# Batched cross-attention with routed experts: LayerNorm of x applied to a feature-first copy from the host, the mean subtracted on GpSimd

### Which function is being tuned?

```python
x = x + tanh(g_xattn) * xattn(layernorm(x), ctx, ctx, Wq, bq, Wk, bk, Wv, bv, Wo, bo)   # x, ctx: 32 x 256 x 512 f32
x = x + tanh(g_ffn) * ffn(layernorm(x), gate_w, gate_b, w1, w2)                          # 32 experts, hidden 2048
# layernorm: (x - m) / sqrt(v + 1e-5), over the 512 features
# xattn: 16 heads of 32; q from layernorm(x), k and v from ctx; softmax over 256 keys; output projection
# ffn: softmax over the 256 tokens for each expert, top 8 tokens; each expert gets one merged row per batch,
#      w1, gelu, w2; its output is added back to the 8 tokens, by their probabilities
```

### What was edited?

For batches 1 to 31 the host gives x a second time, features first (xf). It is loaded into the place of the old xt. The rows as they were before go into the place of ctx (x_nat, shared in turn with the ctx of the next batch) and serve for mean and variance only. Mean and inverse deviation of the 256 tokens, 4 numbers per partition, are stored to DRAM and loaded back as one row of 512 numbers in every partition (rows). GpSimd subtracts the mean row from xf (centre, 2 operations of 128x512), VectorE multiplies by the inverse row (stretch), both in place; ScalarE casts the high half (high_half_x, one operation of 128x1024), VectorE makes the low half. The turns of x on TensorE and VectorE's LN and cast of it fall away. The high half of ctx is now also cast by ScalarE, in one operation, and ctx is loaded one step later. Batch 0 goes the old way.

```diff
+    xf_raw = xt[:].rearrange("p t n -> p (t n)").rearrange("p (k t) -> p k t", k=KC)
     xT = sh.over("xT", merged_at + TT * D, [P, 2, KC, T], F32R)
     ct = sh.over("ct", biases_at, [P, KC, T])
+    x_nat = ct[:].rearrange("p k t -> p (k t)").rearrange("p (t n) -> p t n", t=TT)
...
+    x_one = x2T_own[:, 1, :, :].rearrange("p k t -> p (k t)").rearrange("p (t n) -> p t n", t=TT)
     x2T = [x2T_own[:, qq, :, :] for qq in range(GB - 1)] + [x2T_last]
-    lg = sb("lg", [P, T])
+    rows = sb("rows", [P, 2, T])
+    lg = rows[:, 0, :]
+    pickedT = rows[:, 1, :].rearrange("p (a t) -> p a t", a=TT)
+    row = rows[:].rearrange("q a t -> q (a t)").rearrange("q (p t j) -> q j t p", t=TT, j=2)
...
             prep = has(b, -1, B - 1)
+            ahead = has(b, -1, B - 2)
+            if ahead:
+                after(sp, xT_lo, 2 * (b + 2))
+                sp.dma_start(xf_raw, xf[b + 2]).then_inc(xf_in, 16)
+            if has(b, 0, B - 1):
+                after(sp, n1_sum, min(2 * (b + 3), 2 * B))
+                sp.dma_start(ct[:], ctx[b + 1]).then_inc(c_in, 16)
+            if ahead:
+                after(sp, n1_step, 4 * (b + 3))
+                after(sp, rows_in, 16 * (b + 1))
+                sp.dma_start(rows_dram, ln1[:, 12:12 + 2 * TT]).then_inc(rows_out, 16)
             if prep:
                 after(sp, q_lo, 2 * (b + 2))
-                for j in range(2):
-                    after(sp, score, H * b + 4 * j + 4)
-                    fill_stack(j, q_stack, 0, (0, 1, 0, 1), q_in[j])
+                after(sp, score, H * b + 4)
+                fill_stack(0, q_stack, 0, (0, 1, 0, 1), q_in[0])
+            if ahead:
+                after(sp, rows_out, 16 * (b + 2))
+                after(sp, r_m, g if k else g - 1)
+                sp.dma_start(rows[:].rearrange("p a t -> p (a t)"),
+                             rows_dram.rearrange("(a p) j -> a (p j)", a=1).broadcast_to([P, 2 * T])).then_inc(rows_in, 16)
+            if prep:
+                after(sp, score, H * b + 8)
+                fill_stack(1, q_stack, 0, (0, 1, 0, 1), q_in[1])
             if isinstance(b, int) and b == B - 2:
                 sp.wait_ge(q_mm, 2 * B)
                 pieces_to(0, 1)
-            if has(b, -2, B - 2):
+            if has(b, -1, B - 3):
                 after(sp, cT_lo, 2 * (b + 2))
-                sp.dma_start(ct[:], ctx[b + 2]).then_inc(c_in, 16)
+                sp.dma_start(x_nat, x[b + 3]).then_inc(x_in, 16)
             if prep:
                 after(sp, score, H * b + 12)
                 fill_stack(2, q_stack, 0, (0, 1, 0, 1), q_in[2])
-            if has(b, -2, B - 3):
-                after(sp, xT_mm, 2 * (b + 3))
-                load(xt, x[b + 3], x_in)
             if prep:
                 after(sp, k_hi, 2 * (b + 2))
                 fill_stack(0, k_stack, 2, (0, 0, 1, 1), k_in[0], (0, 1))
@@ -290,10 +311,9 @@
         load(ct, ctx[0], c_in)
         sp.dma_start(raw[1], wk).then_inc(load_w[1], 16)
         sp.dma_start(raw[2], wv).then_inc(load_w[2], 16)
+        sp.dma_start(x_one, x[1]).then_inc(x_one_in, 16)
         sp.dma_start(bo_row, bo.rearrange("(a n) -> a n", a=1)).then_inc(bo_in, 16)
         sp.dma_start(raw[3], wo).then_inc(load_w[3], 16)
-        sp.wait_ge(xT_mm, 2)
-        load(xt, x[1], x_in)
         run_batches(sp, step)
...
+        def spread_row(j):
+
+            return row[:, j, :, :].unsqueeze(1).broadcast_to([P, 2, TT, P])
+
+        def chunk(i):
+
+            return xf_raw[:, 2 * i:2 * i + 2, :].rearrange("q c (t p) -> q c t p", t=TT)
+
+        def centre(n, i):
+
+            after(pool, xf_in, 16 * n)
+            after(pool, rows_in, 16 * n)
+            nc.gpsimd.tensor_tensor(chunk(i), chunk(i), spread_row(0), ALU.subtract).then_inc(centred, 1)
...
                 last.then_inc(res, 1)
+            if has(b, -1, B - 2):
+                for i in range(2):
+                    centre(b + 2, i)
+            if has(b, 1, B + 1):
                 after_apart(pool, x2_sum, 2 * b, passed_pool)
                 pool.dma_start(x2_dram[2 * g + (k - 1) // 2, :, (k - 1) % 2, :, :], x2[:, q, :, :]).then_inc(x2_out, 16)
...
+        def high_half_ctx(n):
+
+            after(act, c_in, 16 * (n + 1))
+            after(act, v_mm, 2 * n)
+            copy(cT[:, 0, :, :].rearrange("p k t -> p (k t)"), ct[:].rearrange("p k t -> p (k t)")).then_inc(cT_hi, 2)
+
+        def high_half_x(n):
+
+            after(act, n1_out, 2 * (n + 1))
+            after(act, q_mm, 2 * n)
+            copy(xT[:, 0, :, :].rearrange("p k t -> p (k t)"),
+                 xf_raw.rearrange("p k t -> p (k t)")).then_inc(xT_hi, 2)
...
+                if s == 5 and has(b, 0, B - 1):
+                    high_half_ctx(b + 1)
                 if s == 9 and attn:
                     scale(b, 0)
+                if s == 11 and ahead:
+                    high_half_x(b + 2)
...
-        def norm_sums(n, t, src, tile, s_sum, s_mom):
+        def norm_sums(n, t, src, tile, s_sum, s_mom, passed_rows=0):
             nc.vector.bn_stats(tile[:, 6 * t:6 * t + 6], src[:, t, :]).then_inc(s_sum, 1)
             if t == TT - 1:
                 after_apart(dve, s_sum, 2 * n + 2, passed)
+                after_apart(dve, rows_out, passed_rows, passed)
                 for t in range(TT):
                     nc.vector.bn_aggr(tile[:, 12 + 2 * t:14 + 2 * t], tile[:, 6 * t:6 * t + 6]).then_inc(s_mom, 1)
 
-        def norm_step(n, tile, guess, s_step):
+        def norm_step(n, tile, guess, s_step, inverse):
 
             var, y, a = tile[:, 13:16:2], tile[:, 22:24], tile[:, 24:26]
             after(dve, guess, 2 * n + 2)
@@ -527,13 +583,13 @@
             after(dve, s_step, 4 * n + 2)
             nc.vector.tensor_scalar(tile[:, 28:30], tile[:, 26:28], -0.5, 1.5, ALU.mult, ALU.add).then_inc(s_step, 1)
             after(dve, s_step, 4 * n + 3)
-            nc.vector.tensor_tensor(tile[:, 30:32], tile[:, 28:30], y, ALU.mult).then_inc(s_step, 1)
-
-        def norm_apply(n, src, tile, s_step, s_out, dst=None):
+            nc.vector.tensor_tensor(inverse, tile[:, 28:30], y, ALU.mult).then_inc(s_step, 1)
+
+        def norm_apply(n, src, tile, s_step, s_out, dst=None, inverse=30, pitch=1):
             after(dve, s_step, 4 * n + 4)
             for t in range(TT):
                 nc.vector.tensor_scalar((src if dst is None else dst)[:, t, :], src[:, t, :], tile[:, 12 + 2 * t:13 + 2 * t],
-                                        tile[:, 30 + t:31 + t], ALU.subtract, ALU.mult).then_inc(s_out, 1)
+                                        tile[:, inverse + pitch * t:inverse + pitch * t + 1], ALU.subtract, ALU.mult).then_inc(s_out, 1)
...
+        def low_half_ctx(n, i):
+
+            after(dve, cT_hi, 2 * n + 2)
+            after(dve, v_mm, 2 * n)
+            nc.vector.tensor_tensor(cT[:, 1, 2 * i:2 * i + 2, :], ct[:, 2 * i:2 * i + 2, :], cT[:, 0, 2 * i:2 * i + 2, :],
+                                    ALU.subtract).then_inc(cT_lo, 1)
+
+        def spread_row(j):
+
+            return row[:, j, :, :].unsqueeze(1).broadcast_to([P, 2, TT, P])
+
+        def chunk(i):
+
+            return xf_raw[:, 2 * i:2 * i + 2, :].rearrange("q c (t p) -> q c t p", t=TT)
+
+        def stretch(n, i):
+
+            after(dve, centred, 2 * n)
+            nc.vector.tensor_tensor(chunk(i), chunk(i), spread_row(1), ALU.mult).then_inc(n1_out, 1)
+
+        def low_half_x(n, i):
+
+            after(dve, xT_hi, 2 * n + 2)
+            after(dve, q_mm, 2 * n)
+            nc.vector.tensor_tensor(xT[:, 1, 2 * i:2 * i + 2, :], xf_raw[:, 2 * i:2 * i + 2, :],
+                                    xT[:, 0, 2 * i:2 * i + 2, :], ALU.subtract).then_inc(xT_lo, 1)
...
+                if s in (6, 7) and has(b, 0, B - 1):
+                    low_half_ctx(b + 1, s - 6)
+                if s in (2, 6) and b == -1:
                     after(dve, v_mm, 2 * (b + 1))
                     after(dve, c_in, 16 * (b + 2))
                     split_ctx(b + 1, (s - 2) // 4)
                 if s == 6 and k == 1 and fin:
                     add_residual(b - 1, q, 0)
-                if s in (10, 12) and ahead:
-                    after(dve, q_mm, 2 * (b + 2))
-                    both_halves(b + 2, (s - 10) // 2, xT, xT_mm, xT_hi, xT_lo)
+                if s == 10 and ahead:
+                    for i in range(2):
+                        stretch(b + 2, i)
+                if s == 14 and ahead:
+                    for i in range(2):
+                        low_half_x(b + 2, i)
...
                 if s in (0, 1) and ahead:
-                    after(dve, x_in, 16 * (b + 3))
-                    norm_sums(b + 2, s, xt, ln1, n1_sum, n1_mom)
+                    if b == -1:
+                        after(dve, x_one_in, 16)
+                    else:
+                        after(dve, x_in, 16 * (b + 2))
+                    norm_sums(b + 2, s, x_one if b == -1 else x_nat, ln1, n1_sum, n1_mom, 16 * (b + 1))
                 if s == 4 and ahead:
```

(56 more changed lines are left out.)

### What did one profiled run look like?

One profiled execution on the slowest core, in us unless ns is written; L12 is line 12 of the kernel. 1 busy time (PEld: TensorE's weight loads), 2 busy tenths in 40 slices (PEclk: granted clock), 3 DMA queues, 4 the chain that ended last, 5 costly groups with the idle time before them and its releaser, 6 DMA issues.

```text
span 2132.9 us, 38516 instructions
## 1 busy us (share of the span) xinstructions
PE 1841.1 (86%) x13626; PEld 1307.1 (61%) x13626; DVE 1232.3 (58%) x2501; ACT 961.5 (45%) x3069; POOL 148.4 (7%) x196
## 2 busy tenths in 40 slices
PE   6999999999999999999999999967766667667654
PEld 5788888888878888888888888732111111111123
DVE  5788888788878878888888878641000000000025
ACT  3667666666666666766666666630000000000000
POOL 0010011010010010001001101000000000000000
PEclk9999999999999999999999999989788888888865
DMA  7466566555556656656655655779999999999999
GB/s 218 114 165 158 133 152 170 145 151 146 153 150 155 152 151 151 150 138 168 156 135 148 167 149 145 228 283 419 430 426 425 432 426 422 428 430 422 428 342 391
DMA packets 102488, 519.93 MB, mean 244 GB/s; under 512 B 23005, under 2 KB 23261, under 8 KB 78366
## 3 DMA queue, kind: packets, MB, share of 16 engines
q1 hardware_dynamic: 85772, 459.70, 66.0%
q0 software_dynamic: 11856, 40.38, 5.6%
q10 hardware_dynamic: 4698, 17.76, 2.1%
HBM read 344.99 MB, written 38.40 MB: 180 GB/s over the span
## 4 chain that ended last, share of the span: by engine, by line
PE 59%; DMA 23%; DVE 11%; issue 4%; ACT 2%; SPq 1%; DVEq 0%; POOL 0%; ACTq 0%
DMA ring<-L_ffn_w_in 22%; PE A L729 14%; PE A L738 14%; PE TP L778 8%; PE O L790 5%; PE S L768 5%; PE A L1082 4%; PE M L721 3%; DVE xr L1051 2%; DVE negmax L599 2%; PE M L748 1%; SPq L106 1%; DVE pT L612 1%; PE M L816 1%; PE A L1085 1%
## 5 line engine op out<-in xcount | busy, mean ns | idle before, releaser
L395 ACT ACTIVATE pr<-S,negmax 128x256 f32<-128x256 f32 x1024 | 478.5, 473 | 445.3 <-DVE negmax L599 433.9
L599 DVE TENSOR_REDUCE negmax<-S 128x2 f32<-128x512 f32 x512 | 351.7, 687 | 189.9 <-PE S L768 186.4
L778 PE MATMUL TP<-ident,pr 128*128 128x128 f32 x2048 | 307.6, 273 | 1.1 <-ACT pr L395 1.0
L1082 PE MATMUL A<-ring,hT 128*32 128x512 f32 x1024 | 176.2, 851 | 109.4 <-DMA ring<-L_ffn_w_in 107.0
L778 PEld LDWEIGHTS TP<-ident,pr 128*128 128x128 f32 x2048 | 237.3, 140 | 1.9 <-ACT pr L395 1.2
L729 PE MATMUL A<-xT,w_q 128*128 128x256 f32 x1536 | 218.2, 293 | 3.8 <-DVE w_q L689 3.8
L729 PE MATMUL A<-cT,w_k 128*128 128x256 f32 x1536 | 216.0, 291 | 4.3 <-DVE cT L544 3.0
L768 PE MATMUL S<-k_stack,q_stack 128*128 128x256 f32 x1024 | 210.7, 287 | 9.3 <-issue 3.9
L738 PE MATMUL A<-w_o,oT 128*128 128x512 f32 x768 | 210.6, 409 | 0.7 <-DVE oT L590 0.6
L738 PE MATMUL A<-w_v,cT 128*128 128x512 f32 x768 | 208.4, 407 | 0.0
L729 PEld LDWEIGHTS A<-xT,w_q 128*128 128x128 f32 x1536 | 194.9, 194 | 16.5 <-issue 12.4
(11 more groups left out here) (137 smaller groups left out, 2102.4 us busy)
## 6 DMA issues: line engine op xcount, KB each, us to landing
ring<-L_ffn_w_in SPq DMA_DIRECT2D x136, 1024.0 KB, 27.4
ring<-L_ffn_w_in SPq DMA_DIRECT2D x30, 4096.0 KB, 34.6
q_stack<-qk SPq DMA_DIRECT2D x512, 128.0 KB, 2.3
k_stack<-qk SPq DMA_DIRECT2D x512, 128.0 KB, 2.4
xt<-x_in SPq DMA_DIRECT2D x32, 512.0 KB, 3.6
ct<-ctx_in SPq DMA_DIRECT2D x32, 512.0 KB, 3.8
x<-x_in POOLq DMA_DIRECT2D x32, 512.0 KB, 4.9
x_scratch<-x POOLq DMA_DIRECT2D x32, 512.0 KB, 3.4
```

The source lines that it names most:

```text
L395: last = nc.scalar.activation(pr[:, s % 2, q, :], S[s % 2][:, T * q:T * q + T], ACT.Exp, bias=negmax[:, s % 2, q:q + 1], accum_out=den[:, ...
L599: nc.vector.reduce_max(negmax[:, s % 2, :], S[s % 2][:, :].rearrange("p (q t) -> p q t", q=TT), axis=AX.X, negate=True).then_inc(maxed, 1)
L778: last = turn(TP[hh % 2][:, T * kt + P * qt:T * kt + P * qt + P], pr[:, hh % 2, qt, P * kt:P * kt + P], ident[:])
L1082: last = mm(OP[n][B * c:B * c + B, :], hT[:, n, s, B * c:B * c + B], ring[:, PER * n + KC + c, D * s:D * s + D], start=(s == 0), stop=(s = ...
```

### How fast was the old version?

| | |
|---|---|
| time, median of 3 (lowest to highest) | 2128.51 us (2126.81 to 2135.94) |
| profiled execution: own time, span | 2134.71 us, 2132.9 us |
| busy: PE, DVE, ACT, POOL | 1841.1 (86%), 1232.3 (58%), 961.5 (45%), 148.4 us (7%) |
| PE busy in 40 slices of the span, in tenths | 6999999999999999999999999967766667667654 |
| DMA busy in the same slices | 7466566555556656656655655779999999999999 |
| chain that ended last | PE 59%, DMA 23%, DVE 11%, issue 4%, ACT 2% |

### What was predicted before the run?

The prediction took TensorE, busy 979.6 of 1000 us, to bound the kernel. From 2128.5 us it took 37 for the turns of x and added back 9 (4 at the start, 5 for slowed VectorE): 2100 us, range 2084 to 2122.

### Did it help?

About level: a run takes 0.28% more time than it did.

The changed kernel is 0.28% slower: 2138.19 us median (2132.80 to 2143.01, 15 runs) against 2131.24 us (2126.81 to 2137.07, 15 runs) for the kernel before; the ratio is 1.0028, interval 1.0017 to 1.0040. The prediction was 2100 us, range 2084 to 2122.

The account below looks back on a forecast made before the run.

Parts of the forecast that it names:

- TensorE sets the pace, so each us taken from it is gained: Attention batches, 400 to 1400 us: TensorE busy 979.6 of 1000 us, a batch taking 42.6 us, so TensorE bounds it.
- the forecast's price: Turns of x on TensorE: 0.59 us on the chain of waits for each group of four.
- Two groups of turns are 1.18 us a batch, 37 us in all: Turns of x taken from TensorE: two groups of four per batch, 1.18 us saved, 37 us over 31 batches.
- GpSimd's and ScalarE's new work has room: Each batch: ScalarE's two copies, 2.6 us where it idles 14, and GpSimd's two subtractions, about 1.3 us, fit beside TensorE.
- the 1.3 put down: ScalarE's new copies of 1024 elements: below 1.3 us each, from 0.64 us for 512.
- 5 us for VectorE slowed while GpSimd works: Taken off the gain: VectorE slower beside GpSimd, as the cast of cT takes 0.83 us where oT takes 0.69.
- VectorE stands at its product, waiting for GpSimd: GpSimd's strided subtraction late or blocking, next heads' maxima late: 2 us a batch, about 2155 us; slower overall given 0.10.
- the 9 us that the forecast takes off elsewhere: Taken off the gain: 4 us at the start and 5 us for VectorE slowed while GpSimd works.
- 4 us at the start: Taken off the gain: batch 1 must wait for its rows to go to DRAM and back, 4 us.

### Why was the prediction wrong?

The main cause: with the change more of VectorE's work falls under an addition of GpSimd that slows it, and this costs more than the change gains. GpSimd adds a bias to the next residual x (two operations of 128x512, 2.5 us), as soon as a load that follows the store of x2 has landed. The subtraction of the mean, new in the change, keeps GpSimd busy for 3.2 us just when x2 is summed, so store, load and addition come later, while VectorE, with less to do ahead, comes earlier to the small steps of the second LN. These work on 128x2 numbers and take 0.15 to 0.16 us each, but 0.78 and 1.22 us in a batch where the addition runs (in others the LN's operation on the whole of x2 takes 3.02 in place of 0.99 us); the score maxima behind them are late, then ScalarE, then TensorE. With one wait added, so that GpSimd adds only after the second LN, the changed kernel took 2110.15 us in place of 2138.19. The 28 us are what the meetings with the addition cost it. The same wait gave the kernel before 13 us (2131.24 to 2118.24). So the change cost 15 us more of such meetings and was worth 8 us without them; the difference is the 7 us measured. With the subtraction kept and only the store and load moved to another engine's queue the changed kernel took 2114.58 us, and with the subtraction cut to 4 columns 2118.42 us.

A second meeting is smaller and stays when the addition is moved: GpSimd's subtraction itself meets a copy of VectorE (1.78 us in place of 0.43). In the changed kernel with the wait, four batches take 168.0 us on the mean, and 166.8 if each goes as the batches do in which the copy is not met (42.14, 44.44, 40.10 and 40.10 us); over the 32 batches that is some 10 us, an estimate.

In the points below a slot is the time from one of VectorE's 16 score maxima per batch to the next, and batches go in groups of four; the second of each group also holds the routing of the group before. On the chain of the kernel before the two groups of turns of x in one batch are these pieces (start us, us):

```profile
836.39 0.59 PE M L721 x4
...
841.20 0.44 PE M L721 x4
```

- *TensorE sets the pace, so each us taken from it is gained.* This step failed. TensorE is busy for 980 of 1000 us, but what the kernel waited for in part was a path of fixed length (store of x2, load, GpSimd's addition, and behind it VectorE's LN, maximum, exponentials). The kernel before got 13 us quicker by the one wait, with every product and turn of TensorE in place. Six of the eight turns of x left out of it gave a ratio of 0.9990 (0.9977 to 1.0003), where by the forecast's price 27 us should have gone.
- *Two groups of turns are 1.18 us a batch, 37 us in all.* Mis-sized as well. The 0.59 us were read off one of the two groups; on the chain of the same batch the second stands for 0.44. Both hold more than the time that leaving turns out gives back: with three of the four left out in each group, the slot of the first group fell by 0.3 us, 0.11 us a turn, and that of the second by nothing. The whole change saves 0.7 us in an undisturbed batch (40.78 to 40.10 us).
- *GpSimd's and ScalarE's new work has room.* Right for ScalarE: its two casts of 1024 elements take 1.06 and 1.09 us, below the 1.3 put down. TensorE waits 9 us in 1000 for ScalarE's copies of x2T, which it did not before, but only 0.2 once GpSimd's addition is moved. Wrong for GpSimd: there was idle time, but the subtraction stood in front of a store that had none to give. The kernel before with nothing changed but a store and load 1.7 us later took 2159 us, 26 us more than the 2133 us of the kernel before beside it.
- *5 us for VectorE slowed while GpSimd works.* The mechanism was in the forecast, at too low a price and in the wrong place. It was read from the low half of ctx (0.83 against 0.69 us), not from where a block stops the maxima. The 0.83 has gone in the changed kernel (0.68), and the loss sits in the LN steps instead, and in the second batch of each group in the copy that took 1.78 in place of 0.43 us under the subtraction. With the subtraction cut to 4 columns that slot was 0.9 us shorter.
- *VectorE stands at its product, waiting for GpSimd.* This was named as the strongest way to slower, at about 2155 us. It did not occur: 0.5 us of such waiting in 1000. That the kernel came out slower, as this way said, is not to its credit. Its price was worked out without the 9 us that the forecast takes off elsewhere; with them it is 2163 us. The product itself takes 1.10 us, not 0.7 to 0.83, and 1.1 us too even with GpSimd's work nearly gone; VectorE still ends up with less work than before.
- *4 us at the start.* About right in size: the first maximum comes 2.1 us later. But this time moves by some us between runs of like kernels (43.7 to 48.8 us in the changed kernel and those made from it), so it is not shown to be the row's way through DRAM.

The page "SBUF — State Buffer" of the Trainium skill says, under "Who interferes with whom", that a VectorE instruction with two SBUF inputs contends with a GpSimd instruction that reads SBUF, and that the ports are an exclusive lock: the one issued second waits until the first is over. The trace agrees: the LN step that took 1.22 us ended at 718.01 us, the addition at 717.99, and the one before it ended as the first of the two additions did. So 0.16 us of work cost 1.22 here.

What stays open: with the wait, the second batch of each group is still 0.7 us slower than before (45.21 against 44.51 us). Most of that is the copy under the subtraction, whose slot is 0.9 us longer; in the two of six batches where it was not met the batch took 44.44 and 44.49 us, as before the change. What is missing there is the 0.7 us that other batches save, and half a us of it is in the slot where VectorE waits for the addition that follows the load of the next residual, which that batch issues late. This load took 4.78 us on the mean in the changed kernel and 3.77 before (six batches each); which of the new transfers it shares time with was not tried. Nor was the subtraction tried on VectorE, or at a time when it meets neither the copy nor the store.

### What carries over to other kernels?

A share of 98% busy is not a bound: before pricing work taken off the busiest engine, look for paths of fixed length (a store, a load, an operation behind it) that come round in each step, and see what a quicker engine will run into. An operation given to an idle engine also delays all that this engine issues afterwards, DMAs above all. Where GpSimd and VectorE both work, place GpSimd's long operations by a wait, away from VectorE's short operations ahead of the critical one; here one wait was worth 13 us before the change and 28 us after it, and some 10 us were still to be had from the subtraction (an estimate).

### What did the runs show of the hardware?

- VectorE's operation on 128x2 numbers in SBUF took up to 1.27 us beside GpSimd additions of 1.27 to 1.29 us, and 0.15 us without; a copy of 128x512 out of PSUM, started 0.1 us into such an addition, kept its 0.68 us. A copy of 128x512 within SBUF, which repeats each number, took 1.78 us in place of 0.43 under a GpSimd subtraction of 128x512, and 0.43 us in every batch with the subtraction cut to 4 columns.
- A VectorE product of 128x512 with one input read at steps of 16 bytes took 1.10 us, with GpSimd idle as well; the subtraction of the same size without such steps 0.68 us. GpSimd's subtraction with the same steps took 1.61 us, its addition without them 1.32 us. The page "SBUF — State Buffer" of the Trainium skill, under "Door 1: The DMA port swizzle", puts the SBUF's lines at 16 bytes and says that each access to a new line pays; these two pairs of rows go the way it says. The same note counts 4 fp32 numbers, which is this step, as still free, and the rows do not bear that out: 1.10 against 0.68 us. But the slower operations also read their row twice over, so the step alone is not shown to be the reason.
- A turn of x, 128x128, is listed at 279 ns, stood on the chain for 0.11 to 0.15 us (0.44 and 0.59 us for four), and gave back 0.11 us when left out of one group and nothing when left out of the other.
